# First-tile layer 0 with its own slots, PSUM banks and engines

## The edit

The prologue's layer 0 gets slots of its own for the second layer norm and rounding, and other PSUM banks (ffn0_bank, turn_bank, x1T_bank), so that blocks alternate between banks. In the first tile the roundings drop their second pass: the float rows are transposed, and the constant is taken off in the copy out of PSUM; VectorE rounds half of the rows of the first rounding. kind_id of the first tile moves from GpSimd to VectorE, the cast of the feed-forward weights from VectorE to GpSimd, the barred row and the column scores to ScalarE. In all tiles the scans read PSUM, the statistics of the second norm go by pairs of blocks, and the scale rs2 is made once for all four blocks. The weight splits and the fillers get other slots.

```diff
+FIRST_CENTRE = (23, 23, 23, 25)
+FIRST_NORM = (24, 26, 28, 29)
+FIRST_MAX = (25, 27, 28, 30)
+FIRST_ROUND = (26, 28, 30, 31)
+FIRST_TURN = (26, 28, 30, 31)
+FIRST_TAKE = (27, 29, 32, 33)
+FIRST_FFN0 = (27, 29, 32, 33)
+
+FIRST_X1 = {31: (0, 1), 33: (2,), 37: (3,)}
+FIRST_X1T = {32: (0, 1, 2), 38: (3,)}
...
-HIGH_PRE = {3: (0, 1, 2, 3, 4, 5), 8: (6,), 22: (7, 8), 24: (9, 10, 11)}
-LOW_PE = {3: (0,), 9: (1, 2, 3, 4, 5, 6), 20: (7, 8), 28: (9,), 30: (10,), 32: (11,)}
-LOW_TAKE = {7: (0,), 9: (1, 2, 3, 4), 21: (5, 6), 23: (7, 8), 29: (9,), 31: (10,), 33: (11,)}
+HIGH_PRE = {3: (0, 1, 2), 4: (3, 4, 5), 17: (6,), 22: (7, 8), 23: (9,), 24: (10,), 25: (11,)}
+LOW_PE = {9: (0, 1, 2, 3), 20: (4, 5, 6, 7, 8), 24: (9, 10, 11)}
+LOW_TAKE = {9: (0, 1, 2), 14: (3,), 22: (4,), 23: (5, 6), 24: (7, 8), 25: (9,), 26: (10,), 28: (11,)}
...
-IDLE_AFTER = {0: 2, 2: 2, 3: 5, 7: 4, 9: 3, 17: 2, 18: 2, 19: 2}
-IDLE_IN_BANK_OF = {20: (14, 6), 28: (4, 8), 30: (1, 8), 34: (1, 10), 36: (2, 10), 38: (4, 10)}
+IDLE_AFTER = {0: 2, 2: 3, 7: 1, 8: 3, 17: 2, 18: 1}
+IDLE_IN_BANK_OF = {26: (2, 9), 27: (2, 9), 28: (2, 9), 29: (1, 9), 38: (2, 10)}
...
+        def ffn0_bank(t, j):
+
+            return (bank_a, bank_a, gate_ps[:, 1, :], down_ps[:, 0, :])[j] if t == 0 else bank_a
+
+        def turn_bank(t, j):
+            return down_ps[:, 1, :] if t == 0 and j % 2 else bank_b[:, :]
+
+        def x1T_bank(t):
+            return up_ps[:, 1, :] if t == 0 else bank_b[:, :]
...
+                if slot in (2, 3, 4) and t > 0:
...
+            def ffn1_floats():
+
+                pool.wait_ge(wf_in, 48)
+                pool.tensor_copy(wf_raw, wf_raw.bitcast(I32)).then_inc(wfloat_ok, 1)
...
+                if slot == 4 and t == 0:
+                    act.wait_ge(prefix_ok, 1)
+                    act.wait_ge(bar_ok, 1)
+                    act.activation(mrow, pmax[:, 1:S + 1], ACT.Identity, bias=bar_r[:, 0:1]).then_inc(barred_ok, 1)
+                    act.wait_ge(scol_ps, 1)
+                    act.activation(scol[:, :], bank_a[:, 0:NBLK], ACT.Copy).then_inc(scol_ok, 1)
...
-                if slot == Q1_SLOT[1]:
-
-                    act.wait_ge(q1f_ok, 2 * t + 2)
+                if slot == Q1_SLOT[1] and t > 0:
+
+                    act.wait_ge(q1f_ok, 2 * t + 1)
                     at_least(act, q2ps_ok, NBLK * t)
                     act.activation(q1[:, :, :], lnx[:, :, :], ACT.Identity, bias=magic[:, 1:2]).then_inc(q1_ok, 1)
                 if slot == 17:
                     act.wait_ge(q1ps_ok, t + 1)
-                    act.activation(q1T[:, :], bank_a[:, 0:TT // 2].bitcast(BF16), ACT.Copy).then_inc(q1T_ok, 1)
+                    if t == 0:
+                        act.activation(q1T, bank_a[:, :], ACT.Identity, bias=magic[:, 1:2]).then_inc(q1T_ok, 1)
+                    else:
+                        act.activation(q1T, bank_a[:, 0:TT // 2].bitcast(BF16), ACT.Copy).then_inc(q1T_ok, 1)
...
-                    if slot == ROUND_SLOT[j]:
...
+                    if slot == (FIRST_ROUND if t == 0 else ROUND_SLOT)[j]:
...
-                        act.wait_ge(q2f_ok, NBLK * t + j + 1)
-                        at_least(act, q2ps_ok, NBLK * (t - 1) + j + 1)
-                        act.activation(q2[:, j, :], hid[:, j, :], ACT.Identity, bias=magic[:, 1:2])\
-                            .then_inc(q2_ok, 1)
-                    if slot == TAKE_SLOT[j]:
+                        if t > 0:
+                            act.wait_ge(q2f_ok, NBLK * t + j + 1)
+                            at_least(act, q2ps_ok, NBLK * (t - 1) + j + 1)
+                            act.activation(q2[:, j, :], hid[:, j, :], ACT.Identity, bias=magic[:, 1:2])\
...
-                        act.activation(q2T[:, j, :], bank_b[:, 0:TT // 2].bitcast(BF16),
-                                       ACT.Copy).then_inc(q2T_ok, 1)
+                        if t == 0:
+                            act.activation(q2T[:, j, :], turn_bank(t, j), ACT.Identity, bias=magic[:, 1:2])\
+                                .then_inc(q2T_ok, 1)
+                        else:
+                            act.activation(q2T[:, j, :], turn_bank(t, j)[:, 0:TT // 2].bitcast(BF16), ACT.Copy)\
+                                .then_inc(q2T_ok, 1)
...
-                    act.activation(xT_hi[:, :], bank_b[:, :], ACT.Copy).then_inc(xhi_ok, 1)
+                    act.activation(xT_hi[:, :], x1T_bank(t), ACT.Copy).then_inc(xhi_ok, 1)
...
+            def first_kind_id():
+                dve.wait_ge(const_ok, 9)
+                dve.wait_ge(scal_ok, 6)
+                for b in range(NB):
+                    for k in range(3):
+                        ins = dve.tensor_scalar(kind_id[:, b, k, :], ident_bf[:, :], kind_all[:, k, b:b + 1], None,
+                                                ALU.mult)
+                ins.then_inc(kind_ok, 3)
...
-                    dve.tensor_copy(srow, bank_b[0:NB, 0:S]).then_inc(srow_ok, 1)
-                    dve.wait_ge(srow_ok, t + 1)
-                    dve.tensor_tensor_scan(pmax[:, 1:S + 1], srow, srow, NEG, ALU.max, ALU.max)
-                    dve.tensor_tensor_scan(smax[:, 1:S + 1][:, ::-1], srow[:, ::-1], srow[:, ::-1], NEG,
+                    dve.wait_ge(fills_ok, 3)
+                    srow = bank_b[0:NB, 0:S]
+                    dve.tensor_tensor_scan(pmax[:, 1:S + 1], srow, neg_row[:, :], NEG, ALU.max, ALU.max)\
+                        .then_inc(prefix_ok, 1)
+                    dve.tensor_tensor_scan(smax[:, 1:S + 1][:, ::-1], srow[:, ::-1], neg_row[:, :], NEG,
                                            ALU.max, ALU.max).then_inc(scan_ok, 1)
...
+                    if t > 0:
+                        dve.wait_ge(scol_ps, t + 1)
+                        dve.tensor_copy(scol[:, :], bank_a[:, 0:NBLK]).then_inc(scol_ok, 1)
+                        dve.wait_ge(diff_ok, NB * t)
+                        dve.tensor_scalar(mrow, pmax[:, 1:S + 1], bar_r[:, 0:1], None, ALU.add).then_inc(barred_ok, 1)
...
+                    if t == 0:
+                        dve.wait_ge(am1_step, 3)
+                        for j in range(NBLK // 2, NBLK):
+                            ins = dve.tensor_scalar(lnx[:, j, :], lnx[:, j, :], am1[:, 2, j:j + 1], ROUND, ALU.mult,
+                                                    ALU.add)
+                        ins.then_inc(q1f_dve_ok, 1)
...
+                for i in range(2):
+                    if slot == GELU_SLOT:
+                        pair = range(2 * i, 2 * i + 2)
+                        for j in pair:
+                            dve.wait_ge(gelu_ok, NBLK * t + j + 1)
+                            ins = dve.bn_stats(stats2[:, j, :], hid[:, j, :])
+                        ins.then_inc(bns2_ok, 1)
+                        dve.wait_ge(bns2_ok, 2 * t + i + 1)
+                        for j in pair:
+                            ins = dve.bn_aggr(mv2[:, j, :], stats2[:, j, :])
+                        ins.then_inc(mv2_ok, 1)
+                        dve.wait_ge(mv2_ok, 2 * t + i + 1)
+                        at_least(dve, a2_ok, 2 * t)
...
-                        dve.tensor_scalar(rs2[:, j:j + 1], am2[:, 1, j:j + 1], wdeq[:, 1:2], None, ALU.mult)\
-                            .then_inc(am2_step, 1)
-                if slot == 37:
-                    dve.wait_ge(ffn0_ok, NBLK * t + NBLK)
-                    dve.wait_ge(am2_step, 16 * t + 16)
+                        if j == NBLK - 1:
+                            dve.tensor_scalar(rs2[:, :], am2[:, 1, :], wdeq[:, 1:2], None, ALU.mult)\
+                                .then_inc(am2_step, 1)
+                blocks = FIRST_X1.get(slot, ()) if t == 0 else range(NBLK) if slot == 37 else ()
+                if blocks:
+                    dve.wait_ge(ffn0_ok, NBLK * t + blocks[-1] + 1)
...
+                    first_kind_id()
...
-                    ffn1_floats()
+                if slot == 38:
                     mixture_scalars()
...
                 if slot == 17:
-                    pe.wait_ge(q1_ok, t + 1)
-                    for j in range(NBLK):
-                        ins = pe.transpose(bank_a[:, 0:TT // 2].bitcast(BF16)[:, j * P:(j + 1) * P], q1[:, j, :],
-                                           ident_bf[:, :])
+                    if t == 0:
+                        for j in range(NBLK):
+                            pe.wait_ge(q1f_ok if j < NBLK // 2 else q1f_dve_ok, 1)
+                            ins = pe.transpose(bank_a[:, j * P:(j + 1) * P], lnx[:, j, :], ident[:, :])
+                    else:
...
-                    if slot == TURN_SLOT[j]:
-                        pe.wait_ge(q2_ok, NBLK * t + j + 1)
+                    if slot == (FIRST_TURN if t == 0 else TURN_SLOT)[j]:
+                        if t == 0:
+                            pe.wait_ge(q2f_ok, j + 1)
+                        else:
...
+                        if t == 0:
+                            pe.wait_ge(wf_ok, 1)
+                            if j >= 2:
```

(137 more changed lines are left out.)

26 lines of the change are left out of this document (4 added, 22 removed).

## The computation

```python
# x: (8, 256, 128); two layers, each adds to x
# layer 0, condition: additive-attention pooling with one of three masks a row of the batch
scores = tanh(x @ W1 + b1) @ v                       # (B, S)
mask   = prefix | postfix | all-but-self             # chosen by the prompt type of the row
p      = softmax(where(mask, scores, -1e30))
pooled = (p @ x) / count(mask)
# layer 0, feed-forward with fake quantisation (activations to int8, weights to -1, 0, 1)
h = layernorm(pooled); h = round(h * 127 / absmax(h)) ... @ w1q + b1
h = gelu(h); h = layernorm(h); h = round(h * 127 / absmax(h)) ... @ w2q + b2
x = x + h
# layer 1: 8 experts and a shared one, weighted by given gates, then a gated feed-forward
u = sum_e coef[e] * (silu(x @ Wg[e]) * (x @ Wu[e])) @ Wd[e]
x = x + (silu(u @ w_gate.T) * (u @ w_up.T)) @ w_down.T   # int weights / 127
```

## The kernel as it stood

| what | value |
|---|---|
| median of 3 runs | 442.18 us |
| the profiled execution, its time | 440.28 us |
| the profiled execution, its span | 438.5 us |
| TensorE busy, granted clock | 407.6 us (93%), 0.996 |
| VectorE, ScalarE, GpSimd busy | 293.4, 286.7, 199.5 us |
| first gate product of the first tile starts | 51.54 us |
| TensorE busy before it | 41.67 us, fillers among it |

### Its profile

How to read it: one execution, slowest core, us unless ns; L and a number is a source line. 1 busy time by engine, 2 the same in 40 slices (tenths; PEclk the granted TensorE clock), 3 DMA queues, 4 the chain that set the end, 5 groups by cost and what they waited for, 6 DMA issues and landing times.

```text
span 438.5 us, 6085 instructions
## 1 busy us (share of the span) xinstructions
PE 407.6 (93%) x1909; PEld 305.2 (70%) x1913; DVE 293.4 (67%) x618; ACT 286.7 (65%) x497; POOL 199.5 (45%) x211
## 2 busy tenths in 40 slices
PE   8888799989899998999999998999999999999984
PEld 5656566867567766777677766777677888888852
DVE  3789368689796565867995575867985654544543
ACT  5388765777788447487696547577696555555553
POOL 8311162526355463533546552643656245355431
PEclk9999999999999999999999999999999999999989
DMA  7551301021000000000000000000000000000001
GB/s 243 145 147 48 97 25 49 25 70 51 1 1 0 26 0 0 2 0 1 25 0 2 24 1 0 1 1 1 25 1 0 1 0 2 0 0 1 1 0 51
DMA packets 14769, 11.73 MB, mean 27 GB/s; under 512 B 1424, under 2 KB 11920, under 8 KB 14736
## 3 DMA queue, kind: packets, MB, share of 16 engines
q1 hardware_dynamic: 14496, 11.32, 8.9%
q10 hardware_dynamic: 240, 0.02, 0.0%
HBM read 10.28 MB, written 1.05 MB: 26 GB/s over the span
## 4 chain that ended last, share of the span: by engine, by line
PE 47%; DVE 19%; ACT 17%; issue 12%; POOL 4%; another core or an unknown queue 0%; ACTq 0%; DVEq 0%; POOLq 0%
DVE silu L960 8%; ACT silu L646 6%; PE gate_ps L1167 5%; PE up_ps L1167 5%; PE down_ps L1167 5%; PE up_ps L1168 5%; PE down_ps L1168 5%; PE gate_ps L1168 4%; PE down_ps L1170 4%; PE up_ps L1170 4%; PE gate_ps L1170 4%; ACT h_hi L639 3%; DVE lnx L871 2%; ACT L646 1%; ACT hid L616 1%
## 5 line engine op out<-in xcount | busy, mean ns | idle before, releaser
L546 POOL TENSOR_TENSOR h_lo<-silu,h_hi 128x512 fp32r<-128x512 f32 x115 | 153.5, 1335 | 166.7 <-ACT h_hi L639 166.5
L960 DVE TENSOR_TENSOR silu<-silu,up_ps 128x512 f32<-128x512 f32 x156 | 106.8, 684 | 101.0 <-ACT silu L646 52.1
L639 ACT ACTIVATE h_hi<-silu 128x512 fp32r<-128x512 f32 x156 | 98.4, 631 | 109.2 <-DVE silu L960 109.2
L646 ACT ACTIVATE silu<-gate_ps 128x512 f32<-128x512 f32 x156 | 91.3, 586 | 13.3 <-PE gate_ps L1170 7.6
L1167 PE MATMUL gate_ps<-xT_hi,wx_hi 128*128 128x512 f32 x140 | 61.2, 437 | 2.7 <-ACT silu L646 2.4
L1167 PE MATMUL up_ps<-xT_hi,wx_hi 128*128 128x512 f32 x144 | 58.8, 408 | 3.0 <-DVE silu L960 2.8
L1167 PE MATMUL down_ps<-h_hi,wx_hi 128*128 128x512 f32 x144 | 57.2, 397 | 0.0
L1170 PE MATMUL down_ps<-h_hi,wx_lo 128*128 128x512 f32 x144 | 56.9, 395 | 0.0
L1170 PE MATMUL up_ps<-xT_hi,wx_lo 128*128 128x512 f32 x144 | 56.9, 395 | 0.0
L1168 PE MATMUL down_ps<-h_lo,wx_hi 128*128 128x512 f32 x144 | 56.8, 395 | 0.0
L1168 PE MATMUL up_ps<-xT_lo,wx_hi 128*128 128x512 f32 x144 | 56.7, 394 | 0.0
(11 more groups left out here) (203 smaller groups left out, 580.1 us busy)
## 6 DMA issues: line engine op xcount, KB each, us to landing
stage<-in_L_cond_Wg SPq DMA_DIRECT2D x8, 256.0 KB, 3.5
stage<-in_L_cond_Wu SPq DMA_DIRECT2D x8, 256.0 KB, 2.7
stage<-in_L_cond_Wd SPq DMA_DIRECT2D x8, 256.0 KB, 3.4
xin<-in_x SPq DMA_DIRECT2D x4, 256.0 KB, 2.7
out<-x_all SPq DMA_DIRECT2D x4, 256.0 KB, 2.2
x_all<-in_L_ffn_w SPq DMA_DIRECT2D x2, 256.0 KB, 3.7
b_bc<-in_L_ffn_b SPq DMA_DIRECT2D x1, 256.0 KB, 5.0
g_bc<-in_L_ffn_ln_g SPq DMA_DIRECT2D x1, 256.0 KB, 5.0
```

The costliest lines, as they stand in the source:

```text
L546: pool.tensor_tensor(h_lo[:, g % RING, :], prod[:, g % 3, :], h_hi[:, g % RING, :].bitcast(F32), ALU.subtract).then_inc(lo_pool_ok, 1)
L639: act.activation(h_hi[:, g % RING, :], prod[:, g % 3, :], ACT.Copy).then_inc(hi_ok, 1)
L646: act.activation(silu[:, g % 3, :], gate_ps[:, g % 2, :], ACT.Silu, scale=step).then_inc(silu_ok, 1)
L960: dve.tensor_tensor(prod[:, g % 3, :], silu[:, g % 3, :], up_ps[:, g % 2, :], ALU.mult)\
```

## A guess before measuring

TensorE was taken to bound the kernel once the first expert product starts, behind a serial prologue. Prologue 8.5 us plus later tiles 0 to 1 gave 442.2 - 9 = 433.2 us, range 430.0 to 436.6.

## On the chip

The edit saved 1.5% of the run time.

| what | before | changed |
|---|---|---|
| median | 442.51 us (4 runs, 441.34 to 444.47) | 435.48 us (4 runs, 435.46 to 436.42) |
| ratio of the two | | 0.985, 95% interval 0.9818 to 0.9882 |
| the profiled execution: its time, its span | 440.28, 438.5 us | 436.42, 434.6 us |
| mean granted clock of that execution | 0.996 | 0.979 |
| first gate product of the first tile starts | 51.54 us | 46.56 us |

What follows compares the result with a forecast made beforehand.

Steps and rivals of the forecast that it cites:

- kind_id on GpSimd holds up the masks: First tile's scores: mask products wait for GpSimd's kind_id, 4.47 us up to 13.65; moving it to VectorE helps save 3.4 us.
- The first Exp, forecast for 12.9: First tile's scores: with all score changes together, the first Exp begins near 12.9 instead of 16.31 us, saving 3.4 us.
- The first rounding saves 1.8 us more: First tile: cast on GpSimd, no second pass, VectorE rounding half the rows save about 1.8 us; z near 23.5, not 28.77.
- my two instants: First tile's prologue: the forecast starts of the first Exp, near 12.9 us, and of z, near 23.5 us.
- ScalarE, loaded with weight splits, sets the pace of the second rounding: First tile, between GELU and first rounding: eleven splits and three copies, some 7 us, make ScalarE, not VectorE, the pace setter.
- The forecast end near 41 us: First tile's second rounding: without four second passes of about 0.72 us, the last q2T copy ends near 41, not 48.70.
- The tail to the first gate product: End of the first tile's prologue: from last q2T copy to first gate product, near 2 us instead of 2.8.
- The later tiles save 0 to 1 us, off TensorE's path: Tiles after the first: the score row copy and three small scale operations fall away from each, saving 0 to 1 us.
- The strongest way to a slower time: Prologue: fewer fillers idle TensorE, the clock falls, 20 us of products take twice as long, costing 10 us: 443.5 us.
- prologue gain: First tile's layer 0: the first gate product starts near 43 instead of 51.54 us, 8.5 us earlier.

## Afterwards

### Why the prediction was right in direction and too high in size

The forecast was 433.2 us with a range of 430.0 to 436.6; the measured 435.48 lies inside. The likeliest gain was put at 9 us, the measured one is 7.0.

**Main cause.** The first tile's layer 0, which runs alone ahead of the stream of products, got shorter: the first gate product starts at 46.56 us instead of 51.54. With only this part of the change, and the later tiles exactly as before, the kernel took 436.76 us against 441.67 for the kernel before beside it, 4.9 us of gain. The later tiles bring the remaining 1 to 2 us. Within the prologue two parts were put back singly, kind_id and the second passes of the second rounding; the cast on GpSimd, VectorE's half of the first rounding and the new PSUM banks were not, so their shares are not shown.

**"kind_id on GpSimd holds up the masks."** Right. The six operations took 4.47 us on GpSimd and 1.05 on VectorE. Put back on GpSimd alone, they made TensorE wait 1.97 us, the first gate product came 1.8 us later, in part because the fall of the clock lay later there, and the kernel took 437.51 us. The first Exp, forecast for 12.9, started at 13.85. What held it then was the chain of row maxima on VectorE, here its last operation before and changed:

```profile
13.29 0.42 DVE L831 TENSOR_TENSOR mrow_two<-hid,mrow_two 2x256 fp32r<-2x256 f32 x1
```

```profile
12.41 0.41 DVE L881 TENSOR_TENSOR mrow_two<-hid,mrow_two 2x256 fp32r<-2x256 f32 x1
```

It ends 0.9 us earlier than before, at 12.82, so no Exp near 12.9 was to be had. VectorE's own kind_id did not delay it: that ended at 8.98, and the scans then waited 0.29 us more for the score products, which themselves began at 8.21 instead of 8.05. With the second passes put back, in an execution whose clock was 1.00 here, TensorE even waited 0.93 us for the maxima:

```profile
12.55 0.49 PE L1175 MATMUL bank_a<-mrow_two,neg_sel 34*128 34x512 f32 x1 [0.93 <-DVE mrow_two L876]
```

In the changed kernel's trace this product, which spreads the maxima behind VectorE's chain, took 0.79 us at the lower clock, against 0.49 at the higher; with the fillers behind the score products put back, in an execution at clock 1.00, Exp began at 13.38. So about half of the miss is the maxima and half the clock. The GPSIMD Engine Reference of the Trainium skill (section "Engine selection") sends elementwise work to VectorE, but puts one-input operations on GpSimd at roughly line rate. Here the two moves disagree: the cast of 128x1152 took GpSimd 1.14 us (VectorE 1.81 before, while for part of it GpSimd was adding into xin), whereas kind_id was four times slower there; for small operations with a scalar from memory the measurement decides.

**"The first rounding saves 1.8 us more; z (the first feed-forward product, scaled on VectorE) comes near 23.5."** This is the step that failed. z came at 26.13, so the lead grew only from 2.5 to 2.6 us. Two things are in it. The clock fell to 0.50 from 10.2 to 17.0 us, so the fillers and pooling products behind Exp ran at half speed: the first eight pooling products took 1.77 us instead of 1.16. In an execution whose clock stayed up, that of the kernel with the five fillers behind the score products put back, z came at 24.84; that is 1.3 us of the 2.6 missed. The other half is a sum made too short: Exp began there at 13.38, 0.5 us late by the maxima, and I had counted the passes taken away and not the chain that stays, pooling, statistics, GpSimd's power (1.04 us), norm, maxima, transposes and copy. At clock 1.00 it took 11.5 us from Exp to z, against 12.5 before and the 10.6 that my two instants imply: the first rounding saved 1.0 us where 1.8 were forecast.

**"ScalarE, loaded with weight splits, sets the pace of the second rounding."** Right in the main. With the second pass of 0.72 us a block put back, the kernel took 438.98 us, ScalarE ran without a gap and the stretch from z to the last copy of q2T grew from 18.2 to 20.1 us. But VectorE is close behind: its last scale is ready at 41.78, and the rounding (0.80), the transposes (0.66) and the copy (0.69) that must follow would end at 43.9 at the earliest, an estimate from these rows, against the measured 44.31. Taking more work off ScalarE alone would win at most some 0.4 us there. The forecast end near 41 us became 44.31, nearly all of it the late z: from z the forecast was 17.5 us, the measured 18.2. The chain of waits of the changed kernel adds a partner that I had not named: in this stretch it goes back and forth between ScalarE's copies and TensorE's products for the weight splits (start us, us, what):

```profile
33.58 1.10 PE up_ps L1138 x2
34.67 0.23 PE up_ps L1140
34.91 0.86 PE gate_ps L1138 x2
35.76 0.23 PE gate_ps L1140
35.99 0.86 PE gate_ps L1138 x2
36.85 0.23 PE gate_ps L1140
37.08 0.86 PE up_ps L1138 x2
37.94 0.23 PE up_ps L1140
38.17 0.45 PE bank_b L1229 x4
38.62 0.02 issue
38.65 0.70 ACT q2T L671
```

The transposes of the first block (L1229) stand behind four splits in TensorE's order; the block's rounding had ended at 37.84 and they start at 38.01, so this order costs little here. The tail to the first gate product took 2.25 us, about the 2 that were said.

**"The later tiles save 0 to 1 us, off TensorE's path."** Wrong in mechanism, and somewhat too small. TensorE did wait there, 1.3 us a tile, for Exp ahead of the pooling products; with the scores scanned where they lie in PSUM it was 0.2. That the scan is the reason follows from the order of the work; the run that put the copy back put later statistics back as well. Of this, 0.3 us a tile is given back: the up product waits 0.9 instead of 0.6 us for VectorE. A later tile without a fall of the clock went from 96.75 to 96.10 us. When the score row was copied again but the new orders of VectorE stayed, both waits stood together and the kernel took 438.97 us; with the orders taken back too, 436.76. Which of VectorE's two new orders (the bar ahead of the combined maximum, the statistics ahead of the denominators) costs the 0.3 us was not tried.

**"The strongest way to a slower time: fewer fillers, the clock falls, 20 us of products at twice their duration give back 10 us: 443.5 us."** The sum should read 443.2 (433.2 and 10). It happened in part. The clock did fall in the scores, for 6.8 us, and what it cost, about 1.3 us at the first gate product (46.56 against 45.28 in the execution with fillers put back), is far from 10 us, since this stretch is mostly waits of other engines. The forecast looked for the fall in the prologue alone. Where TensorE bounds the kernel, falls of only 3.4 us cost as much: the stretch behind the first gate product took 96.67 us with the fall near 58, and 95.06 without one in the kernel with fillers put back; the next tile took 97.31 with the fall near 157, and the tile behind it, without one, 96.10. So the falls of this one trace come to some 4 us. The four runs of the changed kernel had mean clocks of 0.979 to 0.982, 15 of 19 runs of before 0.983 to 0.989; why they are lower is not shown. But the fillers are not shown to be the cause: with the five after the score products put back, the clock stayed at 1.00 in one execution and fell in the next, and the medians (435.15 and 434.95 us) are the changed kernel's within their spread.

So the total lies inside the range because the range was wide enough for the miss of 2.6 us at z, and because two misses partly cancel: a prologue gain of 5.0 instead of 8.5 us, and 1 to 2 us in later tiles that I had as 0 to 1. What the later tiles gave beyond the forecast was luck, as its mechanism was not foreseen. The traced pair, 3.9 us apart, would by itself have understated the gain, since its execution of before ran at a mean clock of 0.996 and most others of that kernel at 0.98 to 0.99.

### What to carry to other kernels

In a serial prologue, moving an operation to an engine that is idle at that moment is worth what the next waiter waits, so lay out the whole chain that remains before crediting the pieces that go. When a stage is shortened on one engine, check which queue already holds other work there; here ScalarE's eleven splits and three copies set the pace, and four passes put back into that queue cost 1.9 us. And when a part is undone to measure it, undo its orders too: half an undo gave 438.97 us, the whole 436.76.

### What the runs showed of the hardware

**The clock fell while TensorE was busy.** In the changed kernel TensorE is busy for all but some 0.1 us from 7 us to the fall at 10.2, from 8.2 us on with thin work, 32-row products of 256 columns and products of one column. In a later tile of the same trace the same kind of products ends 1.2 us ahead of a fall, at 157.0:

```profile
153.80 1.02 PE L1156 MATMUL bank_b<-hid,vsel 32*2 32x256 f32 x4 [0.54 <-ACT hid L619]
154.75 1.05 PE L1160 MATMUL bank_a<-vcol,hid 32*128 32x1 f32 x8
155.73 0.50 PE L1249 MATMUL gate_ps<-xT_hi,wx_hi 128*128 128x512 f32 x1
...
158.72 0.63 PE L1250 MATMUL up_ps<-y_lo,wf 128*128 128x512 f32 x1
```

Products of 512 columns go from 0.39 to 0.63 us behind it. The eight traces of this case (one of the kernel before, one of the changed kernel, six of the changed kernel with a part put back) show nine falls between 52 and 400 us, and each began during these thin products or within 1.2 us of their end. That the products are the reason is not shown: they come three times in that stretch of each trace, 24 times in all, and 15 times no fall followed, in the traced execution of before not once. The Trainium skill, in "TensorE: Matmul & The Clock Gate" (section "The HAM clock gate"), says that the clock depends on TensorE's recent activity and that the moment of a change varies from run to run with the same kernel. The traces agree and go further: of the kernel with five fillers put back, the same instructions run twice had the clock at 1.00 and at 0.79 in the stretch from 8 to 16 us, so that a fall came in one and not in the other.

**The mean clock roughly orders the runs.** Over 19 runs of the kernel before, spans went from 438.2 us at 0.996 to 441.8 at 0.980, with 438.9 to 440.9 at 0.986, so a comparison of single executions can carry up to 3.6 us that have nothing to do with the change.

**GpSimd's small operations vary in price.** The same six operations for kind_id took 4.47 us in the kernel before and 3.55 when put back into the changed one, and over all tiles of the kernel before a single one took 0.59 to 1.39 us (0.24 on VectorE); what makes the difference was not tried.
